# Routing the last group of pass 1 four tokens a round in a one-core mixture-of-experts and attention block

## The chip, the core and the metric

The kernel runs on one core of one Trainium2 chip. The metric is the device time of one execution in microseconds (us). Three executions of the kernel before took 1083.24, 1079.94 and 1079.8 us; the median is 1079.94 us.

## The reference

The input is 32 sequences of 256 rows with 128 channels, 8192 rows in all. Three steps change it in place:

```
x = x + 0.5 * ffn(layernorm(x))      # pass 0
x = x + attn(layernorm(x))
x = x + 0.5 * ffn(layernorm(x))      # pass 1, the same weights

ffn:  logits = x @ Wg + bg                    # 8 experts, softmax, the two best are kept
      h  = gelu(x @ W1[e] + b1[e])            # 128 -> 512
      eo = h @ W2[e] + b2[e]                  # 512 -> 128
      out = sum over the two experts of probability * eo
attn: 16 heads of 8 channels, each row looks at itself and the 8 rows before it
```

## The kernel before

The rows are four groups of 2048. A group is 128 partitions with 16 rows each, and the text calls these 16 the tokens of a partition. Groups 0 to 3 are routed in pass 0, and as groups 4 to 7 again in pass 1, so that **group 7** is the last one routed.

Routing one group goes as follows. The scalar engine (ACT) normalises its rows into `xn_r`. TensorE (PE) transposes them through a PSUM bank, ACT copies the transposed rows back to SBUF, and PE multiplies them with `Wg` to get the logits. VectorE (DVE) finds the two best experts of each token (`route`), PE counts ranks (`rank`), and DVE makes the destination slot of each row. For the four groups of pass 0 the transposes go in *quads*: four tokens fill one of two whole banks (4 and 5), ACT copies 512 columns at once into `xnT_p`, and PE then makes four logits (`turn_quad`, `quad_logits`, `copy_turned`). For the four groups of pass 1 they go in *pairs*: `make_logits` uses one half bank (`turn_bank`) for two tokens a round, in nine rounds, and each round's transposes wait until ACT has emptied that half bank. The reason for two forms is that `xnT_p` and bank 4 belong to attention's preparation of queries, keys and values while pass 1 begins, and bank 6 to attention's scores.

Next, GpSimd (POOL) scatters the rows of a group to DRAM, sorted by expert, with 32 indirect writes, one for each token and choice (line 579). In pass 1 they go in eight **bursts** of four, and GpSimd waits for each burst to land before it goes on. A quarter of the group (two bursts) needs its high halves (`hi`, ACT line 670), its low halves (line 1035) and its gates (line 1046) on DVE.

The sorted rows are worked off in seven **parts**: 0 to 3 are the four groups of pass 0, part 4 is groups 4 and 5, part 5 is group 6, part 6 is group 7. A part is a run of **tiles** numbered through the kernel: part 4 has tiles 96 to 135, part 5 tiles 136 to 159, part 6 tiles 160 to 183. The first 15 (part 4: 31) tiles of a part are wide (256 rows), the others narrow (128). For each tile the SyncE queue loads transposed rows (line 466), PE multiplies up (line 949), ACT applies gelu (line 756), PE multiplies down (line 966), DVE scales the result into one of four `y_sb` buffers (line 1412, called the tile's y here; DVE's n-th instruction of this line is tile n - 1), and GpSimd scatters it to `y_pairs` (line 596, two indirect writes for a wide tile, one for a narrow one). DVE's y of tile n + 4 waits for the scatter of tile n. A part may be loaded only when all rows of its group have landed (line 460), and after SyncE has cleared the ends of the expert regions with eight writes (line 453). The results are added to the rows in `combine` (lines 1126 and 1128), from `y_in`, which SyncE loads (line 496).

On each engine five streams (routing `r`, experts `e`, attention `a`, its preparation `p`, high and low halves `h`; on GpSimd `s` and `y`, on SyncE `t` and `y`) are merged by a written string of letters, one letter a step: `take_turns(PE_ORDER, r=routes(), e=experts(), a=attends(), p=prepares())`. These strings set all order in the kernel; each engine executes its own string in sequence, and semaphores tie the engines together.

## Time and profile before

| what | us |
|---|---|
| median of three executions (lowest, highest) | 1079.94 (1079.8, 1083.24) |
| the profiled execution: its own time | 1078.9 |
| its span, from the first to the last instruction | 1077.2 |
| PE busy | 879.2 (82%) |
| GpSimd busy | 664.1 (62%) |
| DVE busy | 644.6 (60%) |
| ACT busy | 500.3 (46%) |

Busy shares are averages over stages of very different kind. DVE is nearly always busy from about 400 to 680 us, where attention stands; from 800 us on the experts fill PE and DVE does little. Mean granted TensorE clock over the span is 0.93 of full speed. A wait is to be read from its stage: the rows of the section below are from the last third of the span.

### The profile page before, as it was taken

To read this page: it belongs to the slowest core of one execution; us is meant where nothing else is said; L and a number is where in the kernel's file an instruction comes from. 1 tells how busy PE (TensorE), PEld (TensorE's weight loads), DVE (VectorE), ACT (ScalarE), POOL (GpSimd) and SP (SyncE) were. 2 spreads that over 40 slices of the span, in tenths; PEclk is the share of its full clock that TensorE was granted. 3 is DMA by queue.
4 is the path that set the end of the run, shared out by engine and by line. 5 is a ranking of instruction groups with operands and counts; after the bars stand their busy time and mean duration, and the time that the engine had idled before them with its cause. 6 is when DMAs were issued, how large, how long until landed. Compare 5 with 4: busy or idle time off the path is not lost. (4 is left out here: it accounts for less than half of the span.)

```text
span 1077.2 us, 22506 instructions
## 1 busy us (share of the span) xinstructions
PE 879.2 (82%) x6345; PEld 739.0 (69%) x6345; DVE 644.6 (60%) x1309; ACT 500.3 (46%) x1215; POOL 664.1 (62%) x593
## 2 busy tenths in 40 slices
PE   3426997999898999988989649898967959973994
PEld 3425886888677877877778546687856857862883
DVE  5757265233587988988879989687951601300332
ACT  4443644565243737456364145645325525431442
POOL 3376777767787773556576466356766665655562
PEclk9999989999898999999999879999987989985997
DMA  8913323642135210351122211322222224632773
GB/s 284 262 61 77 89 68 81 162 88 73 50 87 134 54 42 18 97 115 33 34 59 33 92 58 36 54 53 70 55 55 63 64 69 86 157 104 57 170 208 132
DMA packets 170344, 96.44 MB, mean 90 GB/s; under 512 B 137696, under 2 KB 154390, under 8 KB 169332
## 3 DMA queue, kind: packets, MB, share of 16 engines
q1 hardware_dynamic: 152276, 59.29, 23.9%
q0 software_dynamic: 17952, 35.71, 10.6%
q8 instruction: 60, 0.98, 0.4%
q14 instruction: 56, 0.46, 0.1%
HBM read 25.77 MB, written 52.35 MB: 73 GB/s over the span
## 5 line engine op out<-in xcount | busy, mean ns | idle before, releaser
L596 POOL DMA_INDIRECT y_pairs<-y_sb,tile_ids x305 | 354.2, 1161 | 227.1 <-issue 141.6
L756 ACT ACTIVATE h_f<-bank,b_cols 128x256 f32<-128x256 f32 (+1 forms) x736 | 264.2, 438 | 312.7 <-PE bank L949 306.9
L579 POOL DMA_INDIRECT x_sorted<-hl,slots_all x256 | 301.3, 1177 | 172.0 <-issue 82.8
L966 PE MATMUL bank<-w_sb,h_f 128*128 x2440 | 338.6, 291 | 1.8 <-ACT h_f L756 1.8
L966 PEld LDWEIGHTS bank<-w_sb,h_f 128*128 128x128 f32 x2440 | 301.5, 199 | 21.4 <-issue 3.1
L949 PE MATMUL bank<-xsT,w_hl 128*128 128x256 f16 (+1 forms) x2208 | 249.2, 264 | 27.0 <-DMA xsT<-x_sorted 24.8
L949 PEld LDWEIGHTS bank<-xsT,w_hl 128*128 x2208 | 196.4, 102 | 56.5 <-issue 32.8
L1412 DVE TENSOR_TENSOR y_sb<-bank,tile_ids 128x256 f32<-128x256 f32 (+1 forms) x184 | 68.9, 376 | 265.4 <-PE bank L966 202.6
L960 PE MATMUL bank<-b_hl,ones_b 64*128 x184 | 48.8, 265 | 59.9 <-DVE y_sb L1412 59.5
L960 PEld LDWEIGHTS bank<-b_hl,ones_b 64*128 64x128 f16 x184 | 17.0, 93 | 97.6 <-issue 94.0
L1197 DVE TENSOR_TENSOR prod<-score,qkv 128x2304 f32<-128x2304 f32 x32 | 81.6, 2550 | 0.2
L1151 DVE TENSOR_TENSOR prod<-qkv 128x2304 f32<-128x2304 f32 x32 | 81.4, 2552 | 0.2
L867 PE MATMUL bank<-prod,ident 128*128 128x256 f32 x288 | 70.3, 396 | 2.6 <-DVE prod L1197 2.5
L854 PE MATMUL bank<-prod,ident 128*128 128x288 f32 x256 | 64.6, 409 | 0.4 <-DVE prod L1151 0.4
L685 ACT COPY qkv<-bank 128x384 f32<-128x384 f32 (+1 forms) x96 | 41.3, 450 | 50.4 <-PE bank L840 28.7
L867 PEld LDWEIGHTS bank<-prod,ident 128*128 128x128 f32 x288 | 56.1, 201 | 11.1 <-DVE prod L1197 3.0
L854 PEld LDWEIGHTS bank<-prod,ident 128*128 128x128 f32 x256 | 48.5, 192 | 14.9 <-DVE prod L1151 1.5
L1035 DVE TENSOR_TENSOR hl<-xn_r,hl 128x1024 f16<-128x1024 f32 x24 | 29.3, 1223 | 46.1 <-ACT hl L670 46.0
L670 ACT CAST hl<-xn_r 128x1024 f16<-128x1024 f32 x24 | 24.9, 1044 | 67.6 <-DMA x_sorted<-hl,slots_all 67.6
L840 PE MATMUL bank<-wqkv,xnT_p 128*128 128x384 f32 x128 | 48.8, 509 | 3.6 <-ACT qkv L685 3.5
L614 ACT ACTIVATE xn_r<-x_sb,shift_r,rstd_r 128x128 f32<-128x128 f32 x96 | 39.0, 486 | 10.7 <-DVE shift_r L1022 10.7
L840 PEld LDWEIGHTS bank<-wqkv,xnT_p 128*128 128x128 f32 x128 | 22.3, 194 | 18.4 <-ACT qkv L685 10.5
(159 smaller groups left out, 842.1 us busy)
## 6 DMA issues: line engine op xcount, KB each, us to landing
y_in<-y_pairs SPq DMA_DIRECT2D x28, 512.0 KB, 5.0
x_sorted<-no_rows SPq DMA_DIRECT2D x7, 720.0 KB, 9.0
y_pairs<-y_sb,tile_ids POOLq DMA_INDIRECT x305
x_sb<-in_L_attn_x SPq DMA_DIRECT2D x4, 1024.0 KB, 6.6
x_sorted<-hl,slots_all POOLq DMA_INDIRECT x256
x_sorted<-no_rows SPq DMA_DIRECT2D x56, 72.0 KB, 1.6
out<-x_sb SPq DMA_DIRECT2D x3, 1024.0 KB
xsT<-x_sorted SPq DMA_TRANSPOSE x184
```

The lines of the kernel that those rows point to most:

```text
L579: pool.indirect_dma_start(out=x_sorted[p], out_offset=bass.IndirectOffsetOnAxis(ap=slots_all[:, at:at + 1], axis=0), in_=hl[:, c % 2, i // ...
L596: pool.indirect_dma_start(out=y_pairs, out_offset=bass.IndirectOffsetOnAxis(ap=tile_ids[:, t.n % IDS, i, 0:1].bitcast(U32), axis=0), in_=y ...
L756: ins = act.activation(h_part(t, b)[:, k, :], bank[h_banks.uses[u][0]][:, k * t.slots:(k + 1) * t.slots], ACT.Gelu, bias=b1_cols[:, bass.d ...
L840: pe.matmul(prep_bank[k % PREPS][:, 0:3 * D], xnT_p[:, k - RADIUS, 1:1 + P], wqkv[:], start=True, stop=True).then_inc(qkv_done, 1)
L854: ins = pe.matmul(score_bank[c % 2][:, 0:JH * W * HEADS].rearrange("p (n h) -> p n h", h=HEADS), ident[:], products[:, :, d, :], start=(d ...
L867: ins = pe.matmul(score_bank[c % 2][:, 0:JH * D].rearrange("p (j d) -> p j d", d=D), ident[:], prod[:, c % 2, :, w, :], start=(w == 0), st ...
L949: ins = pe.matmul(dst, w1_flat[:, bass.ds((e * HC + c) * (2 * P) + ws * P, P)], slots_of(t)[:, s], start=(n == 0), stop=(n == 2))
L960: pe.matmul(into, ones_b2[:], b2_hl[:, bass.ds(e * D, D)].rearrange("k (o d) -> k o d", o=1) .to_broadcast([2 * B2_LO, t.halves, D]), star ...
L966: ins = pe.matmul(into[:, half, :], h_part(t, c // t.per)[:, c % t.per, half * P:(half + 1) * P], w2_flat[:, bass.ds((e * HC + c) * D, D)] ...
L1151: ins = dve.tensor_tensor(prod[:, prod_of[c]], q_ap.to_broadcast([P, JH, W, D]), windows(lo, D), ALU.mult)
L1197: dve.tensor_tensor(prod[:, c % 2].rearrange("p j w (h d) -> p j w h d", d=DK), score[:, lo:lo + JH].rearrange("p j w (h o) -> p j w h o", ...
L1412: dve.tensor_tensor(y_sb[:, t.ring, 0:t.halves], y_bank(t), tile_ids[:, t.n % IDS, 0:t.halves, 1:2] .to_broadcast([P, t.halves, D]), ALU.m ...
```

## The change

Group 7 gets the quad form. `by_quads(q)` is true for groups 0 to 3 and for the last one; `quad_no` numbers its quads after those of pass 0. Its logits and ranks go to bank 6 and not to bank 5; its transposes go through banks 4 and 5, its transposed rows into `xnT_p`. It waits for what held these before: the projections of all groups (`qkv_done`, `qkv_ready`), the slots of group 6 and the last attention addition. The nine steps of `make_logits(7)` become eight steps of `turn_and_weigh(7)`, and ACT's eight copies become four. All five order strings are new.

```diff
-    "rrrrrrrrrrrrrrrrrrerrrrrrrrreeeeeeeeeeeeeeeeeeeeeeeeeeeeeeeeeeeeeerreeeeeeeerrrrrreeeeeeeeeeeeeeeeeeeeeeeeeee"
+    "rrrrrrrrrrrrrrrrrrerrrrrrrrreeeeeeeeeeeeeeeeeeereereeeeeeeeeeeeerrreeeeeeeeeeeerreeeeeeeeeeeeeeeeeeeeereeeee"
...
+        def by_quads(q):
+
+            return q < G or q == 2 * G - 1
+
+        def quad_no(q, i):
+            return min(q, G) * QUADS + i
+
         def logit_bank(q):
-            return bank[6][:, 0:J * E] if q < G else bank[5][:, 2 * P:2 * P + J * E]
+            return bank[6][:, 0:J * E] if by_quads(q) else bank[5][:, 2 * P:2 * P + J * E]
 
         def rank_bank(q):
-            return bank[6][:, J * E:(2 * J + 1) * E] if q < G else bank[5][:, 0:(J + 1) * E]
+            return bank[6][:, J * E:(2 * J + 1) * E] if by_quads(q) else bank[5][:, 0:(J + 1) * E]
...
             def copy_turned(q):
-                if q < G:
-                    act.wait_ge(logits_made, q)
+                if by_quads(q):
+                    if q < G:
+                        act.wait_ge(logits_made, q)
+                    else:
+                        act.wait_ge(qkv_done, G * KV)
                     for i in range(QUADS):
-                        act.wait_ge(quads_turned, q * QUADS + i + 1)
+                        act.wait_ge(quads_turned, quad_no(q, i) + 1)
...
             def turn_quad(q, i):
-                n = q * QUADS + i
-                pe.wait_ge(norm_r.xn_ready, 2 * n + 2)
+                n = quad_no(q, i)
+                pe.wait_ge(norm_r.xn_ready, q * PAIRS + 2 * i + 2)
+                if q >= G and i == 0:
+                    pe.wait_ge(slots_ready, q)
+                    pe.wait_ge(qkv_ready, G * KV)
...
             def quad_logits(q, i):
                 if q and i == 0:
                     pe.wait_ge(slots_ready, q)
-                pe.wait_ge(quads_ready, q * QUADS + i + 1)
+                if q >= G and i == 0:
+                    pe.wait_ge(attn_added, G * CH)
+                pe.wait_ge(quads_ready, quad_no(q, i) + 1)
...
-                yield from turn_quad(0, 0)
-                for i in range(QUADS):
-                    if i + 1 < QUADS:
-                        yield from turn_quad(0, i + 1)
-                    yield from quad_logits(0, i)
+                def turn_and_weigh(q):
+                    yield from turn_quad(q, 0)
+                    for i in range(QUADS):
+                        if i + 1 < QUADS:
+                            yield from turn_quad(q, i + 1)
+                        yield from quad_logits(q, i)
+
+                yield from turn_and_weigh(0)
...
                 for q in range(G, 2 * G):
-                    yield from make_logits(q)
+                    yield from turn_and_weigh(q) if by_quads(q) else make_logits(q)
                     yield from rank(q)
```

The new strings show best as instructions. First PE, where group 7 is routed, in the kernel before: L814 are the transposes of a pair, L808 its logits, L949 the up-projection of tile 119, L960 and L966 the down-projection of tile 118 (ISA rows are address registers).

```order
L949 ISA
L949 MATMUL bank<-xsT,w_hl 128x256
L808 MATMUL bank<-wg_sb,xnT_r 128x8 x2
L814 MATMUL bank<-ident,xn_r 128x128 x2
L808 MATMUL bank<-wg_sb,xnT_r 128x8 x2
L814 MATMUL bank<-ident,xn_r 128x128 x2
L960 ISA
L960 MATMUL bank<-b_hl,ones_b 128x256
L966 ISA
L966 MATMUL bank<-w_sb,h_f 128x128 x2
L966 ISA
L966 MATMUL bank<-w_sb,h_f 128x128 x2
```

The same place on PE in the kernel after: L797 are the transposes of a quad, L808 its four logits, L967 the up-projection of tile 125, L978 the down-projection of tile 124.

```order
L967 ISA
L967 MATMUL bank<-xsT,w_hl 128x256
L808 MATMUL bank<-wg_sb,xnT_p 128x8 x4
L797 MATMUL bank<-ident,xn_r 128x128 x4
L808 MATMUL bank<-wg_sb,xnT_p 128x8 x4
L797 MATMUL bank<-ident,xn_r 128x128 x4
L808 MATMUL bank<-wg_sb,xnT_p 128x8 x8
L978 ISA
L978 MATMUL bank<-b_hl,ones_b 128x256
```

The nine pair rounds stood among tiles 118 to 120. Now the first two quads are turned inside tiles 120 and 121, and the rest stands in one piece behind the up-projection of tile 125; the rank of group 7, which was inside tile 122, is inside tile 126.

On GpSimd, from group 6's last burst to the end, before (L579 are scatters of sorted rows, four to a burst; L596 scatters of results):

```order
L579 DMA x_sorted<-hl,slots_all 18688x144 x4
L596 DMA y_pairs<-y_sb,tile_ids 16384x128 x12
L579 DMA x_sorted<-hl,slots_all 18688x144 x4
L596 DMA y_pairs<-y_sb,tile_ids 16384x128 x13
L579 DMA x_sorted<-hl,slots_all 18688x144 x12
L596 DMA y_pairs<-y_sb,tile_ids 16384x128 x24
L579 DMA x_sorted<-hl,slots_all 18688x144 x4
L596 DMA y_pairs<-y_sb,tile_ids 16384x128 x9
L579 DMA x_sorted<-hl,slots_all 18688x144 x12
L596 DMA y_pairs<-y_sb,tile_ids 16384x128 x45
```

And after (L586 and L603 are the same lines), again from group 6's last burst on:

```order
L586 DMA x_sorted<-hl,slots_all 18688x144 x4
L603 DMA y_pairs<-y_sb,tile_ids 16384x128 x11
L586 DMA x_sorted<-hl,slots_all 18688x144 x16
L603 DMA y_pairs<-y_sb,tile_ids 16384x128 x26
L586 DMA x_sorted<-hl,slots_all 18688x144 x12
L603 DMA y_pairs<-y_sb,tile_ids 16384x128 x9
L586 DMA x_sorted<-hl,slots_all 18688x144 x4
L603 DMA y_pairs<-y_sb,tile_ids 16384x128 x43
```

Group 6's last burst moves from before tile 119's scatter to before tile 126's. Of group 7's eight bursts one stood before tile 125, three before 136, one before 148 and three before 154; now four stand before 136, three before 149 and one before 156.

On DVE, where part 5 begins, before (L1412 the y of tiles 127 to 135 and on; L1035, L1039 and L1046 the low halves, row numbers and gates of group 7's third and fourth quarter):

```order
L1412 TENSOR_TENSOR y_sb<-bank,tile_ids 128x128 x9
L1035 TENSOR_TENSOR hl<-xn_r,hl 128x8x128
L1039 COPY hl<-row_ids 128x8
L1046 COPY hl<-gates 128x8
L1412 TENSOR_TENSOR y_sb<-bank,tile_ids 128x256 x4
L1035 TENSOR_TENSOR hl<-xn_r,hl 128x8x128
L1039 COPY hl<-row_ids 128x8
L1046 COPY hl<-gates 128x8
L1412 TENSOR_TENSOR y_sb<-bank,tile_ids 128x256 x6
L1126 TENSOR_TENSOR x_sb<-y_in,x_sb 128x512
```

And after (L1430 is the y; L1144 and L1146 add the results of group 4's rows, L1053, L1057 and L1064 are the quarters):

```order
L1430 TENSOR_TENSOR y_sb<-bank,tile_ids 128x128 x6
L1144 TENSOR_TENSOR x_sb<-y_in,x_sb 128x512
L1146 TENSOR_TENSOR x_sb<-y_in,x_sb 128x512
L1144 TENSOR_TENSOR x_sb<-y_in,x_sb 128x512
L1146 TENSOR_TENSOR x_sb<-y_in,x_sb 128x512
L1430 TENSOR_TENSOR y_sb<-bank,tile_ids 128x256 x2
L1053 TENSOR_TENSOR hl<-xn_r,hl 128x8x128
L1057 COPY hl<-row_ids 128x8
L1144 TENSOR_TENSOR x_sb<-y_in,x_sb 128x512
L1146 TENSOR_TENSOR x_sb<-y_in,x_sb 128x512
L1144 TENSOR_TENSOR x_sb<-y_in,x_sb 128x512
L1146 TENSOR_TENSOR x_sb<-y_in,x_sb 128x512
```

The additions of the first group's results, which stood behind the y of tiles 145 and 147, now stand before the y of tiles 136 and 138, and group 7's third quarter, which stood before tile 136's y, stands before tile 138's.

## Rows read from the trace of the kernel before

**Rows 1.** Windows by stage (us): busy of each engine, clock, DMA share.
```profile
core 0: us, PE busy (x) PEld busy (x) DVE busy (x) ACT busy (x) POOL busy (x), PEclk, DMA share, GB/s
677.00:800.50 123.50, 107.20 (x786) 92.09 (x786) 94.63 (x150) 56.32 (x123) 71.65 (x55) 0.94 0.27 58
800.50:888.80 88.30, 68.28 (x566) 59.50 (x564) 29.15 (x105) 39.71 (x105) 55.50 (x57) 0.88 0.25 65
966.00:990.00 24.00, 3.77 (x25) 3.24 (x23) 0.29 (x1) 1.14 (x4) 11.98 (x13) 0.58 0.24 64
```

**Rows 2.** The chain that ended last, where parts 5 and 6 meet.
```profile
961.62 0.96 POOL x_sorted L579
...
981.62 2.29 DMA x_sorted<-hl,slots_all
```

**Rows 3.** SyncE: its wait for group 7's rows, and the clearing writes before.
```profile
SPq L460 <- DMA x_sorted<-hl,slots_all: 11.3, 1, 11.3
963.86 8.72 SPq L453 DMA_DIRECT2D x_sorted<-no_rows  x8
```

**Rows 4.** Timeline of GpSimd, 883 to 985 us: start, duration, idle before.
```profile
883.38 0.97 POOL L579 DMA_INDIRECT x_sorted<-hl,slots_all  x1 [0.30 <-issue]
...
906.74 0.99 POOL L596 DMA_INDIRECT y_pairs<-y_sb,tile_ids  x1 [4.17 <-DMA x_sorted<-hl,slots_all]
...
938.58 0.99 POOL L596 DMA_INDIRECT y_pairs<-y_sb,tile_ids  x1 [3.19 <-issue]
939.87 0.98 POOL L596 DMA_INDIRECT y_pairs<-y_sb,tile_ids  x1 [0.30 <-issue]
...
984.89 0.99 POOL L596 DMA_INDIRECT y_pairs<-y_sb,tile_ids  x1 [2.31 <-DMA x_sorted<-hl,slots_all]
```

**Rows 5.** Timeline of DVE, attention's end and part 4's tiles.
```profile
793.40 1.22 DVE L1035 TENSOR_TENSOR hl<-xn_r,hl 128x1024 f16<-128x1024 f32 x1 [6.84 <-ACT hl L670]
...
799.66 0.87 DVE L1243 TENSOR_TENSOR x_sb<-bank,x_sb 128x256 f32<-128x256 f32 x2 [3.55 <-PE bank L886]
...
806.55 0.42 DVE L1412 TENSOR_TENSOR y_sb<-bank,tile_ids 128x256 f32<-128x256 f32 x1
...
834.14 0.43 DVE L1412 TENSOR_TENSOR y_sb<-bank,tile_ids 128x256 f32<-128x256 f32 x1
...
867.28 0.29 DVE L1412 TENSOR_TENSOR y_sb<-bank,tile_ids 128x128 f32<-128x128 f32 x1 [4.08 <-DMA y_pairs<-y_sb,tile_ids]
871.64 0.29 DVE L1412 TENSOR_TENSOR y_sb<-bank,tile_ids 128x128 f32<-128x128 f32 x1 [4.07 <-DMA y_pairs<-y_sb,tile_ids]
...
880.96 0.29 DVE L1412 TENSOR_TENSOR y_sb<-bank,tile_ids 128x128 f32<-128x128 f32 x1 [1.49 <-PE bank L966]
```

**Rows 6.** PE busy in windows: lines L814, L808 (pairs), L784, L793 (quads).
```profile
800.50:834.20 33.70, 4.30 (x16) 3.01 (x16) 0.80 0.23 62
800.50:834.20 33.70, 6.02 (x32) 6.04 (x32) 0.80 0.23 62
120.00:150.00 30.00, 2.07 (x16) 1.81 (x16) 0.84 0.28 72
120.00:150.00 30.00, 5.40 (x32) 5.31 (x32) 0.84 0.28 72
```

**Rows 7.** DVE timeline in part 5; the load of `y_in` (the page's DMA issues).
```profile
896.31 0.42 DVE L1412 TENSOR_TENSOR y_sb<-bank,tile_ids 128x256 f32<-128x256 f32 x1 [1.44 <-PE bank L966]
899.81 0.43 DVE L1412 TENSOR_TENSOR y_sb<-bank,tile_ids 128x256 f32<-128x256 f32 x1 [3.08 <-PE bank L966]
...
910.11 1.23 DVE L1035 TENSOR_TENSOR hl<-xn_r,hl 128x1024 f16<-128x1024 f32 x1 [2.86 <-ACT hl L670]
...
y_in<-y_pairs SPq DMA_DIRECT2D x28, 512.0 KB, 5.0
```

**Rows 8.** Timeline of PE at part 6's first tiles (24, then 12 matmuls).
```profile
989.87 4.74 PE L949 MATMUL bank<-xsT,w_hl 128*128 128x256 f16 x24
...
996.64 1.47 PE L949 MATMUL bank<-xsT,w_hl 128*128 128x256 f16 x12
```

More of the change, by code:

```diff
@@ L95 @@
[L95 removed]
+    "sssssyyyyysyyysyyyyyyyyyysyyyyyysyyyyyyyyyysyyyyyyyyysysyyyysyyyyyyyyyyyyysyyssyyyyyyyyyyyyyyyyyyyssyssssyyssy"
+    "yyyyyyyyyyssssssssyyysyyyysyyyyyyyysyysyysyyyyysyyyysyysyyyyyyyyyyssssyyyyyyyyyyyyysssyyyyyyysyyyyyyyyyyyyyyyy"
     "yyyyyyyyyyyy"
```

46 lines of the change are left out of this document (22 added, 24 removed).

## The prediction

> **What bounds the kernel now.** I read first a table of windows by stage, then the chain that ended last, then the timelines of GpSimd and DVE at the places where the chain changes engine. The windows show that three stages follow attention's heavy stretch. Until attention's end at 800.5 us PE is 87% busy (107.2 of 123.5) and DVE 77%. From there to 888.8 PE is busy 68.3 of 88.3. Between 966 and 990 PE does almost nothing: 3.8 of 24 us, at a granted clock of 0.58 [rows 1]. The chain shows what that last gap is: GpSimd's last three bursts of group 7, and the landing of the last one [rows 2]. SyncE waits 11.3 us for them, after the 8.7 us in which it clears region ends [rows 3]. So part 6 starts when group 7's last burst has landed, at 984.9 [rows 4], and everything behind that is a fixed run of experts. The question is when that last landing comes in the new order.
>
> That time has two pieces: when tile 135, the last of part 4, is done (880.96 in [rows 5]), and how long GpSimd and PE then need to the last burst: 984.89 - 880.96 = 103.9 us.
>
> **The change part by part.** All sums are made against the profiled execution: 1078.9 us of its own, 1077.2 of it span. The median of the three runs is 1.04 higher; I add that at the end.
>
> *(a) To attention's end.* The new PE order has one and a half more tiles ahead of the last attention addition (tile 116 is finished, tile 117 is up). A tile takes 899.81 - 896.31 = 3.5 us where nothing hinders [rows 7], so this adds 5.2 to an engine that is 87% busy. Five of group 6's pair rounds now stand ahead of the y of tile 96. A round in group 7 has (4.30 + 6.02) / 8 = 1.3 us of PE work [rows 6]; 5 x 1.3 = 6.5, of which I count half, 3.3, since the other half can lie under gelu waits. Against this, DVE's wait of 6.84 us at 793.4 goes [rows 5]: it waited for high halves, and these for the fourth of group 6's bursts, which now has fewer bursts stacked ahead of it on GpSimd, since they are spread over tiles 99 to 126. Together +1.7. Ends: -5.1 if the wait goes and only a third of the 5.2 shows and no round, +8.5 if the wait stays.
>
> *(b) From attention's end to tile 135.* Four things.
> The tiles already done: -5.2.
> The routing itself. From the y of tile 116 (806.55) to that of tile 119 (834.14) are 27.6 us for three tiles that need 10.5, so 17.1 us went to routing [rows 5]. PE's work in it was 4.30 + 6.02 = 10.3 us, hence 6.8 were waits between a pair's transposes and ACT's copy. A whole group in quads took 2.07 + 5.40 = 7.5 us of PE in pass 0 [rows 6]. New cost 7.5, plus some 1.2 for the two copies that the last logits still wait for: 8.7 instead of 17.1, or -8.4. By then normalisation lies five tiles back, so that its wait is covered; if the cover is gone, up to 6.8 comes back.
> The burst that stood before tile 125 goes behind tile 135. It made DVE wait 4.08 and 4.07 us for a free `y_sb` buffer [rows 5]: -8.2.
> Group 6's last burst moves to before tile 126 and will hold a buffer in the same way, but GpSimd is less behind there: half of that, +4.1. DVE's plan of part 6 (line 1307 on) moves from among wide tiles to among narrow ones, which follow each other faster: +2.9, my estimate from a y spacing of 3.5 for wide tiles [rows 7] and of 1.9 for narrow ones, (880.96 - 871.64) / 5 [rows 5].
> Sum: -5.2 - 8.4 - 8.2 + 4.1 + 2.9 = -14.8. Ends: -21.8 (no new hold) and -6 (the burst's hold merely moves and a routing wait stays). Tile 135 thus comes 13 us earlier.
>
> *(c) From tile 135 to the last landing.* Here the same change takes back what it gave. Before, GpSimd had seven bursts and 33 result scatters in this stretch (15 wide tiles twice, and three narrow). A scatter takes 939.87 - 938.58 = 1.29 us. From 883.38 to 984.89 are 101.5; less 33 x 1.29 = 42.6 and one idle spell of 3.2, seven bursts took 55.7, or 7.96 each [rows 4]. After, there are eight bursts and 35 scatters before the last one has landed: +7.96 and +2.58.
> On the Trainium skill's page "DMA: Bandwidth & Descriptors" (section on the anatomy of one SWDGE DMA) the completion of a GpSimd DMA is a fixed cost of about 2 us. The waits behind bursts, 2.31 and 4.17 us [rows 4], keep to this only where no other traffic runs. By that rule a burst would be four issues and 2 us, an estimate of about 7.1, and the sum 0.9 lower. The mean of this stretch is used.
> Then DVE's order holds PE in part 5. Group 7's last quarter stands before the y of tile 140, as before, but ACT makes its high half behind tile 142's gelu, where it was tile 141's; DVE already waited 2.86 there [rows 7], and PE cannot use its single result bank until the y is done. One tile stage more: +3.5. The additions of group 4's rows stand before tiles 136 and 138 and need loads that take 5.0 us [rows 7]; I count them at nothing, since GpSimd is then still in its four bursts and the ring of `y_sb` would stop PE anyway. Without this cover they cost up to 5.
> Sum +14.0. Ends: +8 (the burst alone; PE and GpSimd overlap the rest) and +20 (both holds, and a last burst that meets SyncE's clearing writes).
>
> *(d) Part 6.* PE's first 24 matmuls there took 4.74 us, where 12 later take 1.47 [rows 8], that is 1.8 lost after the idle gap with its low clock. The gap shrinks by about half: -1.0, between -1.8 and 0. Part 6 itself is unchanged in work.
>
> ACT's eight copies become four of twice the width, all beside PE's work: nothing. In pass 0 and attention 0 to 2 the strings differ too, but the tokens ahead of each attention step on DVE, which is full there, are the same or differ by a step or two: nothing, with ends of -4 and +5.
>
> Total: 1078.9 + 1.7 - 14.8 + 14.0 - 1.0 = 1078.8, and with the 1.04 to the median 1079.8; I say 1080.
>
> **The rivals.**
> *Faster: the tail is not PE's or DVE's matter.* If the holds at tiles 138 and 140 lie wholly under GpSimd's bursts, and DVE's wait at 793.4 goes without a new one, (a) is -3, (b) -17 and (c) +10.5: about -11, or 1069. For it speaks that GpSimd is 10 us behind DVE at tile 136 (906.74 in [rows 4] against a y at 896.31 in [rows 7]); against it, that each hold sits in front of a single result bank.
> *Slower: the eighth burst decides.* GpSimd is the only path to part 6. With three bursts in a row before tile 149 (3 x 7.96 = 24 us) the four `y_sb` buffers run out, after two wide and two narrow tiles (2 x 3.5 + 2 x 1.9 = 10.8 us), so PE stands some 13 us, and cannot make that up, as the narrow tiles behind need GpSimd too. It decides as soon as tile 135 gains less than the 10.5 us of the additional burst and scatters. With a gain of 8 in (a) and (b), (c) at +17 and no clock gain the time is 1089. For it: the holds of 4.1 us that one burst made [rows 5]. Against: before, three bursts in a row also stood there, at tile 154.
> *Slower: the change doesn't do what it says.* The quads wait for ACT, whose normalisations now stand singly between gelus; the 6.8 stays, tile 135 gains 6, and the time is 1087.
> *Slower from early on:* group 3's last burst stands three tiles later on GpSimd, and DVE waits for it in attention 1: up to +5, 1085.
>
> **How the numbers follow.** Three runs differ by 0.3%, so a measurement tells 0.3% (3.2 us) from no change at best; "same" is 1076.7 to 1083.2. My forecast, no change, has 0.36; within it the range is that band. The faster rival has 0.32. The slower ones have 0.18, 0.08 and 0.06, together 0.32. The bounds of (a) to (d) taken half way give 1068 to 1092, and leave about 0.1 on each side.
>
> **What would show it.** In the changed kernel: (b) is right if the y of tiles 116 to 126 come 3.5 us apart, with one gap of some 9 us where quads stand, and if tile 135's y comes near 868. (c) is right if GpSimd has eight bursts and 35 scatters behind tile 135 and the last lands near 985; DVE should wait for ACT's high halves before the y of tiles 138 and 140. (a) is wrong if attention's last addition is off 802 by more than 6 us. If part 6's load is before 978 or after 992, the forecast is wrong.

## The result, and the profile after

The changed kernel takes 1098.33 us (median of 10 runs, 1091.88 to 1106.54), the kernel before 1079.87 in the same series: a ratio of 1.0176, 95% interval 1.0144 to 1.0207. Forecast were 1080 and a range up to 1092, so it is 1.4 to 2.1% slower where no change was forecast. Ratios compare fast runs alone; of all runs below, three of e7's eight were slow. The profiled execution took 1103.54 us, 5 more than the median, with a span of 1101.8. So the stages below add up to a loss of 24.6 us where the medians differ by 18.5.

Windows by stage, first of the kernel before, then of the changed one. They run from DVE's first score of attention 1, 2 and 3 (line 1172, now 1190) to attention's last addition, then to tile 135's y, then to the load of tile 160 with which part 6 begins. The columns are those of [rows 1].

```profile
406.00:529.70 123.70, 115.69 (x764) 93.82 (x763) 109.47 (x163) 71.96 (x171) 64.07 (x46) 0.97 0.26 62
529.70:664.70 135.00, 104.19 (x642) 83.88 (x641) 120.26 (x207) 57.21 (x138) 83.27 (x63) 0.89 0.20 56
664.70:800.50 135.80, 119.50 (x835) 100.97 (x834) 104.13 (x170) 62.63 (x136) 78.99 (x59) 0.95 0.25 55
800.50:881.20 80.70, 68.28 (x566) 59.50 (x564) 29.10 (x105) 39.71 (x105) 50.58 (x52) 0.89 0.25 64
881.20:984.60 103.40, 72.82 (x615) 63.05 (x615) 16.30 (x37) 35.81 (x98) 61.39 (x63) 0.86 0.42 104
```

```profile
402.70:537.00 134.30, 122.13 (x804) 99.88 (x803) 109.70 (x163) 68.18 (x164) 71.57 (x51) 0.95 0.27 61
537.00:686.80 149.80, 106.90 (x595) 81.78 (x594) 125.00 (x220) 62.61 (x148) 89.04 (x69) 0.79 0.17 51
686.80:824.90 138.10, 124.37 (x874) 104.40 (x873) 102.20 (x157) 58.76 (x130) 79.68 (x61) 0.95 0.26 56
824.90:892.50 67.60, 62.21 (x528) 54.72 (x526) 27.89 (x103) 37.58 (x97) 43.01 (x43) 0.92 0.27 66
892.50:1009.90 117.40, 78.59 (x624) 67.19 (x624) 22.38 (x47) 36.08 (x98) 68.98 (x71) 0.83 0.51 121
```

Attention 1 is 10.6 us longer and attention 2 14.8. Attention 3 is 2.3 longer, the way to tile 135 13.1 shorter, the rest up to part 6 14.0 longer. What lies ahead of attention 1 is 3.3 shorter, part 6 itself 0.7. That is the 24.6 us between the two spans, and the loss begins in attention 1, which ends 300 us before PE turns group 7's first quad at 837.

In attention 1 DVE is busy for the same time, 109.5 and 109.7 us, so nearly all of the 10.6 is waiting. In attention 2 it is busy 4.7 longer (the end of group 6's statistics and its first low half, which stood in attention 3, are among it, and group 4's last low half, which stood in attention 1) and waits 10.1 longer. The rows of the waits, from the timelines of the changed kernel: DVE's low halves (line 1053) and additions (1144), ACT's high halves (680), then the transposes' copy behind one of them, and PE's logits behind that copy.

```profile
416.90 1.23 DVE L1053 TENSOR_TENSOR hl<-xn_r,hl 128x1024 f16<-128x1024 f32 x1 [4.43 <-ACT hl L680]
461.19 0.69 DVE L1144 TENSOR_TENSOR x_sb<-y_in,x_sb 128x512 f32<-128x512 f32 x1 [3.44 <-DMA y_in<-y_pairs]
524.55 1.23 DVE L1053 TENSOR_TENSOR hl<-xn_r,hl 128x1024 f16<-128x1024 f32 x1 [4.89 <-ACT hl L680]
591.18 1.22 DVE L1053 TENSOR_TENSOR hl<-xn_r,hl 128x1024 f16<-128x1024 f32 x1 [4.59 <-ACT hl L680]
644.84 1.23 DVE L1053 TENSOR_TENSOR hl<-xn_r,hl 128x1024 f16<-128x1024 f32 x1 [5.87 <-ACT hl L680]
...
415.82 1.05 ACT L680 CAST hl<-xn_r 128x1024 f16<-128x1024 f32 x1 [6.99 <-DMA x_sorted<-hl,slots_all]
590.11 1.04 ACT L680 CAST hl<-xn_r 128x1024 f16<-128x1024 f32 x1 [8.10 <-DMA x_sorted<-hl,slots_all]
591.06 0.37 ACT L671 COPY xnT_r<-bank 128x256 f32<-128x256 f32 x1
643.76 1.04 ACT L680 CAST hl<-xn_r 128x1024 f16<-128x1024 f32 x1 [11.81 <-DMA x_sorted<-hl,slots_all]
...
591.48 0.81 PE L823 MATMUL bank<-wg_sb,xnT_r 128*128 128x8 f32 x3 [6.86 <-ACT xnT_r L671]
```

A high half goes into the `hl` buffer from which a burst two quarters earlier is read, so ACT waits until that burst has landed. At 590 us it waits 8.10 us for group 4's last burst; behind it stand the copies of group 5's transposes, so PE's logits of group 5 wait 6.86, and DVE's low half waits 4.59. That last burst began at 529 us before and begins at 582 now: group 4's routing is some 30 us later on DVE, the bursts follow it, and they went from one run ahead of tile 76's scatter to places among tiles 82 to 85. ACT's waits for landings, from the views of waits of before and after (engine, line, releaser: us in total, times, longest):

```profile
ACT hl L670 <- DMA x_sorted<-hl,slots_all: 82.0, 13, 15.6
```

```profile
ACT hl L680 <- DMA x_sorted<-hl,slots_all: 114.2, 20, 15.6
```

In attention 3 the wait of 6.84 us at 793.4 in [rows 5] is gone, and one of 7.06 has come, for the same burst (the fourth of group 6):

```profile
807.05 1.04 ACT L680 CAST hl<-xn_r 128x1024 f16<-128x1024 f32 x1 [7.46 <-DMA x_sorted<-hl,slots_all]
808.00 0.64 ACT L707 COPY oT<-bank 128x256 f32<-128x256 f32 x2
...
809.68 0.42 DVE L1261 TENSOR_TENSOR x_sb<-bank,x_sb 128x256 f32<-128x256 f32 x1 [7.06 <-PE bank L901]
```

Where DVE stood itself before, ACT now stands, with the copies of attention's output (`oT`) behind it, and DVE's addition waits for PE, which waits for these. The end stretch shows DVE waiting for the rows of group 4, for group 7's last quarter and for the ring of `y_sb` (these answer to [rows 7]), PE waiting for tile 137's load and starting part 6 (to [rows 8]), and GpSimd's first burst of group 7 and two landings (to [rows 4]):

```profile
901.01 0.69 DVE L1144 TENSOR_TENSOR x_sb<-y_in,x_sb 128x512 f32<-128x512 f32 x1 [8.50 <-DMA y_in<-y_pairs]
930.40 1.23 DVE L1053 TENSOR_TENSOR hl<-xn_r,hl 128x1024 f16<-128x1024 f32 x1 [6.37 <-ACT hl L680]
940.06 0.42 DVE L1430 TENSOR_TENSOR y_sb<-bank,tile_ids 128x256 f32<-128x256 f32 x1 [5.74 <-DMA y_pairs<-y_sb,tile_ids]
...
904.96 2.74 PE L967 MATMUL bank<-xsT,w_hl 128*128 128x256 f16 x12 [4.15 <-DMA xsT<-x_sorted]
...
1012.97 5.30 PE L967 MATMUL bank<-xsT,w_hl 128*128 128x256 f16 x24 [6.67 <-DMA xsT<-x_sorted]
...
894.64 0.96 POOL L586 DMA_INDIRECT x_sorted<-hl,slots_all  x1 [0.30 <-issue]
929.47 0.99 POOL L603 DMA_INDIRECT y_pairs<-y_sb,tile_ids  x1 [2.32 <-DMA x_sorted<-hl,slots_all]
1008.43 0.99 POOL L603 DMA_INDIRECT y_pairs<-y_sb,tile_ids  x1 [2.45 <-DMA x_sorted<-hl,slots_all]
```

### The profile page after: what moved, and what is told of

It is laid out like the page before. It is cut to its first block, busy times and chain, and to the rows that moved or that the text cites. A ratio compares the mean times of both kernels' runs of the same rounds, so it can differ in the third digit from the quotient of the medians.

```text
span 1101.8 us, 22513 instructions
## 1 busy us (share of the span) xinstructions
PE 884.4 (80%) x6345; PEld 738.3 (67%) x6345; DVE 646.9 (59%) x1309; ACT 499.1 (45%) x1211; POOL 669.6 (61%) x593
## 4 chain that ended last, share of the span: by engine, by line
PE 25%; POOL 11%; DMA 10%; issue 8%; DVE 6%; SPq 2%; ACT 1%; POOLq 0%; ACTq 0%; DVEq 0%
PE bank L984 11%; POOL x_sorted L586 8%; PE bank L967 7%; DMA x_sorted<-hl,slots_all 7%; POOL y_pairs L603 3%; PE bank L869 1%; PE bank L978 1%; PE bank L855 1%; DMA y_pairs<-y_sb,tile_ids 1%; DVE prod L1215 1%; SPq L459 1%; DVE y_sb L1430 1%; SPq L460 1%; PE bank L823 1%; DMA qkv<-y_pairs 1%
## 5 line engine op out<-in xcount | busy, mean ns | idle before, releaser
L603 POOL DMA_INDIRECT y_pairs<-y_sb,tile_ids x305 | 356.8, 1170 | 257.5 <-issue 146.5
L586 POOL DMA_INDIRECT x_sorted<-hl,slots_all x256 | 304.2, 1188 | 160.0 <-issue 79.0
L967 PE MATMUL bank<-xsT,w_hl 128*128 128x256 f16 (+1 forms) x2208 | 252.0, 266 | 43.2 <-DMA xsT<-x_sorted 32.4
L967 PEld LDWEIGHTS bank<-xsT,w_hl 128*128 x2208 | 197.8, 102 | 75.0 <-issue 51.3
L1430 DVE TENSOR_TENSOR y_sb<-bank,tile_ids 128x256 f32<-128x256 f32 (+1 forms) x184 | 69.3, 376 | 274.9 <-PE bank L984 237.6
L978 PE MATMUL bank<-b_hl,ones_b 64*128 x184 | 49.1, 267 | 44.5 <-DVE y_sb L1430 44.5
L978 PEld LDWEIGHTS bank<-b_hl,ones_b 64*128 64x128 f16 x184 | 17.1, 93 | 82.5 <-issue 79.3
L882 PE MATMUL bank<-prod,ident 128*128 128x256 f32 x288 | 67.5, 386 | 2.4 <-DVE prod L1215 1.2
L882 PEld LDWEIGHTS bank<-prod,ident 128*128 128x128 f32 x288 | 54.1, 194 | 10.5 <-DVE prod L1215 3.0
L869 PEld LDWEIGHTS bank<-prod,ident 128*128 128x128 f32 x256 | 48.6, 190 | 14.8 <-DVE prod L1169 0.6
L855 PE MATMUL bank<-wqkv,xnT_p 128*128 128x384 f32 x128 | 52.3, 536 | 7.0 <-ACT qkv L695 7.0
L1053 DVE TENSOR_TENSOR hl<-xn_r,hl 128x1024 f16<-128x1024 f32 x24 | 29.3, 1222 | 42.9 <-ACT hl L680 42.9
```

The source lines that it names most:

```text
L586: pool.indirect_dma_start(out=x_sorted[p], out_offset=bass.IndirectOffsetOnAxis(ap=slots_all[:, at:at + 1], axis=0), in_=hl[:, c % 2, i // ...
L603: pool.indirect_dma_start(out=y_pairs, out_offset=bass.IndirectOffsetOnAxis(ap=tile_ids[:, t.n % IDS, i, 0:1].bitcast(U32), axis=0), in_=y ...
L855: pe.matmul(prep_bank[k % PREPS][:, 0:3 * D], xnT_p[:, k - RADIUS, 1:1 + P], wqkv[:], start=True, stop=True).then_inc(qkv_done, 1)
L869: ins = pe.matmul(score_bank[c % 2][:, 0:JH * W * HEADS].rearrange("p (n h) -> p n h", h=HEADS), ident[:], products[:, :, d, :], start=(d ...
L882: ins = pe.matmul(score_bank[c % 2][:, 0:JH * D].rearrange("p (j d) -> p j d", d=D), ident[:], prod[:, c % 2, :, w, :], start=(w == 0), st ...
L967: ins = pe.matmul(dst, w1_flat[:, bass.ds((e * HC + c) * (2 * P) + ws * P, P)], slots_of(t)[:, s], start=(n == 0), stop=(n == 2))
```

## The experiments

All of them are the changed code, with other order strings. Where a string is put together from two, each engine takes the steps that began ahead of a given time in one kernel's trace, in that kernel's order, and then all steps that are left, in the other's. "The order before" has group 7's nine pair rounds on PE and eight copies on ACT replaced by eight and four steps of the quad form. Ratios are to the kernel before, run on the same chip beside each set (e1 to e4, e5 to e8, e9 to e12, e13 to e16, e17 and e18). On these chips it took 1077.7 to 1080.6 us, so that between sets the ratios tell more than the medians. The stages are those of the windows above, in us, read in each run's DVE timeline (attention 3 up to the start of its last addition, which makes it some 0.4 us shorter); bold is a stage in the new order. Each stage is read from one execution. In the same order it differs by 2 to 4 us between runs: attention 1 takes 134.3, 136.5 and 138.2 in the changed kernel, e3 and e6.

| run | median | ratio (95%) | att. 1 | att. 2 | att. 3 | to tile 135 | to part 6 |
|---|---|---|---|---|---|---|---|
| before | | 1 | 123.7 | 135.0 | 135.3 | 80.9 | 103.7 |
| changed | 1098.3 | 1.0176 (1.0144, 1.0207) | **134.3** | **149.8** | **137.7** | **67.7** | **117.7** |
| e1 | 1075.4 | 0.9957 (0.9933, 0.998) | 125.5 | 133.5 | 136.7 | 78.3 | 102.7 |
| e2 | 1091.1 | 1.0101 (1.0024, 1.0178) | 123.1 | 135.0 | **147.8** | **67.7** | **117.4** |
| e3 | 1093.5 | 1.0127 (1.0078, 1.0176) | **136.5** | **149.6** | 130.7 | 78.3 | 101.0 |
| e4 | 1097.1 | 1.016 (1.0107, 1.0213) | **129.3** | **147.3** | **137.9** | **66.9** | **120.5** |
| e5 | 1095.9 | 1.0152 (1.0101, 1.0203) | 122.8 | **149.5** | **140.8** | **66.1** | **118.6** |
| e6 | 1101.3 | 1.0211 (1.017, 1.0252) | **138.2** | **147.6** | **126.7** | **71.3** | **118.1** |
| e8 | 1075.9 | 0.9972 (0.9944, 0.9999) | 123.6 | 134.9 | 135.2 | 74.1 | 108.7 |
| e9 | 1099.9 | 1.0184 (1.014, 1.0228) | **137.2** | **149.1** | **137.5** | **65.2** | **121.1** |
| e10 | 1099.5 | 1.0174 (1.0131, 1.0217) | **137.4** | **148.7** | **127.7** | **73.6** | **112.8** |
| e11 | 1077.2 | 0.9972 (0.9943, 1.0002) | 124.2 | 133.7 | 134.8 | **72.2** | 109.3 |
| e12 | 1071.6 | 0.992 (0.989, 0.995) | 124.3 | 133.1 | 134.8 | 77.8 | 104.8 |
| e13 | 1097.2 | 1.0159 (1.0123, 1.0196) | **128.9** | **150.1** | **135.3** | **65.3** | **116.1** |
| e14 | 1094.3 | 1.0102 (1.0068, 1.0137) | **129.2** | **151.0** | **130.5** | **73.2** | **113.1** |
| e15 | 1066.6 | 0.9882 (0.9843, 0.9921) | 122.8 | 134.7 | 124.9 | 84.1 | 103.0 |
| e16 | 1087.9 | 1.0058 (1.0029, 1.0086) | 123.9 | 133.3 | 135.3 | 78.2 | **117.0** |
| e17 | 1073.2 | 0.9977 (0.995, 1.0005) | 124.3 | 134.5 | 125.2 | **81.2** | 108.6 |
| e18 | 1074.9 | 0.9962 (0.9945, 0.9979) | 126.8 | 140.8 | 129.8 | 77.8 | 104.1 |

### Which stretch of the order costs the time: e1 to e5

```diff
 the five order strings
-the new order
+e1: the order before throughout
+e2: the order before up to 665 us (attention 3 begins), then the new one
+e3: the new order up to 688 us (attention 3 begins), then the one before
+e4: the order before up to 430 us, then the new one
+e5: the order before up to 540 us (attention 2 begins), then the new one
```

> The code with quads for group 7, but the five order strings of the kernel before (PE without one of group 7's nine rounds, ACT without four of its eight copies). Theory A (the loss arises in attention 1 and 2, where the new order routes group 4 some 30 us later, its bursts come 39 us later, and DVE then waits for high halves): near the kernel before, 1072 to 1082 us, since the quads alone save at most 8 us of routing between tiles 116 and 119. Theory B (the quads themselves cost the time): 1095 or more. Theory C (the order of attention 3 costs it): as A.

> The same code; the order before for all that starts ahead of 665 us in the trace before (attention 3 begins there), and the new order of what is left behind it. Theory A: the 22 us that attention 3 began later do not arise, 1098 - 22 = 1076, between 1071 and 1083. Theory B: 1095 to 1100. Theory C: 1093 to 1100.

> The reverse: the new order up to where attention 3 begins (688 us in the trace after), then the order before of what is left. Theory A: 1080 + 22 = 1102, between 1094 and 1106. Theory B: 1095 or more. Theory C: near 1080.

> The order before up to 430 us (attention 1 has begun, group 4 is not yet routed), then the new order. Theory A: the whole loss remains, 1098 to 1104, since the new order was even 3.3 us ahead at 406 us. A rival to A that puts the loss into pass 0 (group 3's last bursts, which the new order has two and three tiles later): 1080 to 1088. Theory B and C: 1095 to 1102.

> The order before for all that starts ahead of 540 us in the trace before (attention 2 has begun, group 4's eight bursts are out), then the new order. Theory A1 (the early loss is group 4's routing, 30 us later on DVE, and the bursts behind it): attention 3 begins as in the kernel before, near 665 us, and the time is that of the kernel with the order before up to 665, 1087 to 1094. Theory A2 (it is what the new order puts into attention 2 itself: the additions of group 3's rows and the statistics behind them, and ACT's high halves that wait for group 5's bursts): attention 3 begins 8 to 16 us late, and the time is 1094 to 1100.

e1 takes 1075.4 us, 0.4% less than the kernel before: the quads don't cost the time (Theory B falls), the rest of the order does. e4 has the whole loss, so it does not lie in pass 0. e2 missed what was expected of Theory A, 1091.1 us where it said 1071 to 1083, and e3 lies just under its 1094 to 1106. The new order costs 18.1 us against e1 in its first half alone (e3), 15.7 in its second alone (e2), and 22.9 in both: by these medians the two parts share 11 us, but e2's interval alone is 8 us to either side.

The table shows where. Attention 2 has nearly the length that belongs to its own order, whatever stands ahead: it lasts 147 to 151 us in every run with the new order there and 133 to 135 in every one with the order before, but for e18. The stages behind it depend on what came ahead: attention 3 takes 137.7 in the new order when it begins 22 us late and 147.8 when it begins on time, and in the order before 130.7 when it begins 25 us late (e3). e5 settles A1 against A2: with group 4 routed and scattered as before, attention 2 still takes 149.5. So group 4's late routing is the wait at 590 us, but not what makes attention 2 long.

### The waits: e9, e13, e18, e6

e9 moves low halves and additions on DVE; the first of its places (minus is the changed kernel):

```diff
 L1190 TENSOR_TENSOR score<-bank,window_mask 128x288
 L1169 TENSOR_TENSOR prod<-qkv 128x2304
-L1190 TENSOR_TENSOR score<-bank,window_mask 128x288
-L1053 TENSOR_TENSOR hl<-xn_r,hl 128x8x128
-L1057 COPY hl<-row_ids 128x8
-L1190 TENSOR_TENSOR score<-bank,window_mask 128x288
+L1190 TENSOR_TENSOR score<-bank,window_mask 128x288 x2
...
+L1053 TENSOR_TENSOR hl<-xn_r,hl 128x8x128
+L1057 COPY hl<-row_ids 128x8
 L1430 TENSOR_TENSOR y_sb<-bank,tile_ids 128x128
```

> The changed kernel, in which DVE alone is changed in attention 1 and 2: the low halves of group 4's second and third quarter and of group 5's second and third, and the first two additions of group 2's rows, stand some 3 to 9 us of DVE's work later, so that what they wait for has come. In the changed kernel DVE stood 27 us at these six. Theory W (these waits, by an engine that works in order, are what attention 3's late begin consists of): attention 3 begins 10 to 16 us earlier than in the changed kernel, at 671 to 677 us, and the time is 1086 to 1093, as the order of attention 3 takes part of it back. Rival (GpSimd's bursts are the bound, and DVE only stands at the next quarter instead): attention 3 begins within 5 us of 687, the time 1095 to 1102.

The rival: attention 3 begins at 686.9. DVE stands at the next step instead, as its rows in e9 show (an addition behind PE, a tile's y behind its ring, the next quarter's low half):

```profile
528.28 0.42 DVE L1261 TENSOR_TENSOR x_sb<-bank,x_sb 128x256 f32<-128x256 f32 x1 [6.90 <-PE bank L901]
594.73 0.29 DVE L1430 TENSOR_TENSOR y_sb<-bank,tile_ids 128x128 f32<-128x128 f32 x1 [5.55 <-DMA y_pairs<-y_sb,tile_ids]
661.00 1.23 DVE L1053 TENSOR_TENSOR hl<-xn_r,hl 128x1024 f16<-128x1024 f32 x1 [6.61 <-ACT hl L680]
```

e13 has ACT's high halves later too, and one of DVE's low halves a few steps later than in e9; the place of the 8.10 us on ACT (minus is e9):

```diff
-L671 COPY xnT_r<-bank 128x256
-L680 CAST hl<-xn_r 128x8x128
-L671 COPY xnT_r<-bank 128x256 x3
+L671 COPY xnT_r<-bank 128x256 x4
+L680 CAST hl<-xn_r 128x8x128
```

> The changed kernel with DVE's waiting steps later in attention 1 and 2, as in the run that gained nothing, and now ACT too: the high halves of group 4's second and third quarter and of group 5's second quarter stand behind the transposes' copies and projections' copies that stood behind them (they waited 7.0, 3.7 and 8.1 us there for bursts). Theory Q (ACT's place in its order is the cause: while it stands at a high half, PE's pair rounds behind it stand too): attention 3 begins 7 to 15 us earlier than 687 us, and the time is 1086 to 1094. Rival (the quarters of a group follow each other, high half, low half, burst, landing, and routing begins late: the whole chain is late whatever stands behind): attention 3 begins within 4 us of 687, the time 1095 to 1102.

Between the two theories: attention 3 begins at 681.7, 5 us earlier. Attention 1 falls from 134.3 to 128.9 (129.2 in e14, which contains the same moves), half of what it had lost, so ACT's place in its order was part of the cause there. Attention 2 stays at 150.1, and the time, 1097.2, is the rival's.

The moves did not take DVE's waiting out of attention 2; they shifted it. Its window in e13:

```profile
531.60:681.70 150.10, 104.00 (x585) 78.71 (x585) 124.71 (x220) 62.63 (x148) 90.09 (x70) 0.81 0.17 52
```

DVE waits 25.4 us of it, where it waits 24.8 in the changed kernel, 25.2 in e5, 24.2 in e9 and 14.7 in the kernel before. The three longest in e13 are 4.55 us at 544.7 and 6.56 at 655.9 for high halves, and 5.55 at 591.7 for the ring of `y_sb`, that is for a scatter on GpSimd.

e18 asks the other way round, in the order before: group 5's third low half goes ahead of the additions of group 3's rows.

```diff
+L1053 TENSOR_TENSOR hl<-xn_r,hl 128x8x128
+L1057 COPY hl<-row_ids 128x8
 L1144 TENSOR_TENSOR x_sb<-y_in,x_sb 128x512
...
 L1026 BN_STATS stats_p<-x_sb 128x6 x8
 L1032 TENSOR_SCALAR var_p<-stats_p 128x16
-L1053 TENSOR_TENSOR hl<-xn_r,hl 128x8x128
-L1057 COPY hl<-row_ids 128x8
```

> The code with quads and the order before throughout, but on DVE in attention 2 the low half of group 5's third quarter stands ahead of the four additions of group 3's rows and the statistics behind them (8 us of DVE work), not behind them. The work is the same. Theory F (in the order before these additions fill the time until the burst has landed; in the new order they stand behind the wait): DVE waits 5 to 7 us there, attention 2 lasts 139 to 142 us and not 134, and the time is 1078 to 1083. Rival (DVE makes it up, since it has other waits to give): 1073 to 1077.

The wait comes (a row of e18's DVE timeline, and its windows of attention 2 and 3):

```profile
625.46 1.23 DVE L1053 TENSOR_TENSOR hl<-xn_r,hl 128x1024 f16<-128x1024 f32 x1 [5.46 <-ACT hl L680]
...
530.70:671.50 140.80, 102.40 (x646) 81.89 (x645) 120.62 (x207) 56.94 (x138) 85.50 (x66) 0.88 0.19 55
671.50:801.70 130.20, 115.67 (x827) 98.01 (x826) 104.00 (x169) 62.54 (x136) 74.81 (x57) 0.96 0.26 56
```

DVE's work in attention 2 is the same as in the order before (120.6 against 120.3), the stage is 7.3 us longer than in e1, as Theory F said: in that stage, work that fills the time until a burst lands is worth what it fills. In the new order these additions stand 26 to 31 us later, and the first two end where a wait of 5.87 begins. But attention 3 gives 6.9 of it back, and the time is the rival's, 1074.9. Seven us lost in attention 2 do not reach the end here, which fits that the parts of e2 and e3 do not add.

e6 puts bursts of group 6 earlier on GpSimd:

```diff
-L603 DMA y_pairs<-y_sb,tile_ids 16384x128 x16
+L603 DMA y_pairs<-y_sb,tile_ids 16384x128 x12
 L586 DMA x_sorted<-hl,slots_all 18688x144 x4
 L603 DMA y_pairs<-y_sb,tile_ids 16384x128 x4
 L586 DMA x_sorted<-hl,slots_all 18688x144 x4
-L603 DMA y_pairs<-y_sb,tile_ids 16384x128 x4
+L603 DMA y_pairs<-y_sb,tile_ids 16384x128 x8
```

> The changed kernel, with two of group 6's bursts two tiles earlier on GpSimd: the third before tile 109's scatter (not 111's), the fourth before 111's (not 113's). Theory P (ACT stands at a high half until the fourth burst has landed, 7.5 us, and the o-transposes' copies behind it hold attention's fifth addition on DVE, 7.1 us): the wait goes, attention's end is 5 to 8 us earlier, and the time 4 to 8 us shorter, 1090 to 1094. Rival (the additional bursts hold y_sb buffers of tiles 109 to 113 and PE is the bound there): no gain, 1096 to 1102.

ACT's wait falls from 7.46 to 1.41 us, DVE's from 7.06 to nothing, and attention 3 takes 126.7 and not 137.7. This part of Theory P is shown (e10 and e14, which contain the move, have 127.7 and 130.5). The median is 1101.3 all the same, as the rival said. Of the 11 us, 3.6 come back on the way to tile 135 (71.3 against 67.7), and attention 1 happens to be 3.9 longer; the profiled execution (1096 us) was the fastest of six, and why the rest is not in the median stays open.

```profile
799.03 1.04 ACT L680 CAST hl<-xn_r 128x1024 f16<-128x1024 f32 x1 [1.41 <-DMA x_sorted<-hl,slots_all]
```

### The stretch behind tile 135: e8, e16, e7, e11

e8 moves one burst in the order before, as the change did:

```diff
-L603 DMA y_pairs<-y_sb,tile_ids 16384x128 x12
-L586 DMA x_sorted<-hl,slots_all 18688x144 x4
-L603 DMA y_pairs<-y_sb,tile_ids 16384x128 x13
-L586 DMA x_sorted<-hl,slots_all 18688x144 x12
+L603 DMA y_pairs<-y_sb,tile_ids 16384x128 x25
+L586 DMA x_sorted<-hl,slots_all 18688x144 x16
```

> The code with quads and the order strings before, where one character is moved: group 7's first burst goes from before tile 125's scatter to before tile 136's, as the new order has it. By the prediction's sums tile 135 is 6 to 8 us earlier, the burst costs 8 us behind it, and group 7's third high half waits for it: the last landing comes 4 to 8 us later than without the move, 1079 to 1083. Rival (GpSimd is not the bound there, and the two cancel): 1074 to 1077.

The rival: tile 135 comes 5.5 us earlier than in e1 (4.2 of it in the stage ahead of it), the stretch behind it takes 6.0 longer, the time is the same. An eighth burst behind tile 135 costs nothing on balance. e16 then has the new order behind tile 135 alone, without an additional burst there:

```diff
 the five order strings, code with quads
+the order before up to 881 us, then the new one
```

> The code with quads; the order before up to tile 135 (881 us), with group 7's first burst before tile 125, and the new order from there: three bursts before tile 149, additions before tiles 136 and 138, high halves later. By the prediction's (c) without its additional burst (8.0 of 14.0): 6 us more than with the order before throughout, 1079 to 1084. If the additional burst was nothing and all of the 14 us are these places: 1086 to 1091.

It costs 12.5 us against e1 (1.0% by the ratios), and the stretch is as long as in the changed kernel, 117.0. So the order behind tile 135 makes 14 us by itself: the places of the additions, of the high halves and of the later bursts, which e16 does not separate. Three sorts of wait in e16 (DVE, PE, GpSimd between bursts):

```profile
886.60 0.69 DVE L1144 TENSOR_TENSOR x_sb<-y_in,x_sb 128x512 f32<-128x512 f32 x1 [9.25 <-DMA y_in<-y_pairs]
916.61 1.22 DVE L1053 TENSOR_TENSOR hl<-xn_r,hl 128x1024 f16<-128x1024 f32 x1 [7.31 <-ACT hl L680]
...
890.03 2.64 PE L967 MATMUL bank<-xsT,w_hl 128*128 128x256 f16 x12 [3.47 <-DMA xsT<-x_sorted]
...
890.14 0.96 POOL L586 DMA_INDIRECT x_sorted<-hl,slots_all  x1 [5.89 <-DMA x_sorted<-hl,slots_all]
900.22 0.96 POOL L586 DMA_INDIRECT x_sorted<-hl,slots_all  x1 [5.33 <-DMA x_sorted<-hl,slots_all]
```

e7 takes the additions and their 512 KB loads back to where they stood before, in the changed kernel:

```diff
 DVE, SyncE: additions of pass 1 and their loads
-group 4's additions ahead of the y of tiles 136 and 138, loads behind the loads of tiles 136 and 140
+group 4's additions behind the y of tiles 145 and 147, loads behind the loads of tiles 148 and 151
```

> The changed kernel, with pass 1's additions on DVE and their loads on SyncE at the tiles where the kernel before has them (group 4's behind the y of tiles 145 and 147, loads behind tile 148's). The prediction counted them at nothing, since GpSimd's bursts and the four y_sb buffers would stop PE anyway: then tile 136 is some 4 us earlier, tile 142 is not, and the time is 1096 to 1100. Rival (the 512 KB loads delay the load of tile 137, and DVE's wait of 8.5 us for them holds PE's one result bank, and the rest of part 5 inherits it): tile 142 and the end are 4 to 7 us earlier, 1091 to 1094.

The median of all its eight runs is 1093.7 us, 4.6 less than the changed kernel's, which would be the rival. But its ratio, 1.0117 (1.0074 to 1.016), has an interval that overlaps the changed kernel's, so e7 by itself decides nothing. The stage is read in e10 and e14, which contain the same move and e6's: 112.8 and 113.1 us, where e9 and e13 without them have 121.1 and 116.1. What the prediction counted at nothing is 3 to 8 us in this stretch. Part 6, which now has group 5's additions, gives 4 to 5 of them back: from tile 160's load to the end it takes 96.4 and 95.8 us, where e9 and e13 have 91.4 and 91.6. That the places of the additions cost time to the end of the kernel is not shown.

e11 has the new order only between attention's end and tile 135:

```diff
 the five order strings
+the order before up to 800 us, the new one up to tile 135, then the one before
```

> The code with quads; the order before up to attention's end (800 us), the new order from there to tile 135, and the order before from there, with group 7's first burst before tile 136. By the prediction's (b) without its 5.2 us for tiles done earlier, tile 135 is 8 us earlier than in the kernel before, at 873; by the moved burst, which by itself changed nothing, GpSimd's last landing then follows with 3 to 6 us: 1070 to 1075. Rival (GpSimd is the bound and did not become free earlier): 1075 to 1080.

That stretch is 6.1 us shorter than in e1, the next one 6.6 longer: the rival again. What the new order gains ahead of tile 135 and what the additional burst costs behind it are two ends of one exchange.

### All moves together, and a faster order: e10, e14, e12, e15, e17

```diff
 the new order
+e10: the moves of e9, e6 and e7
+e14: the moves of e13, e6 and e7
 the code with quads
+e12: the new order up to 255 us (pass 0), then the one before
+e15: e12, and group 6's fourth burst directly behind its third
+e17: e15, and the new order between attention's end and tile 135
```

> The changed kernel with all three sets of moves: DVE's waiting steps later in attention 1 and 2, two of group 6's bursts two tiles earlier, and pass 1's additions and their loads at the tiles where the kernel before has them. If the loss consists of these waits, the time is 1076 to 1086. If the parts do not add, since what is saved early is waited for later on GpSimd, 1088 to 1096.

> As the run before this one, and with two of group 6's bursts two tiles earlier and pass 1's additions and their loads at the tiles of the kernel before. Theory Q: 1078 to 1088. Rival: 1093 to 1100, as with the three sets of moves without ACT's.

> The code with quads; the new order up to 255 us, where it was 3 us ahead, and the order before from there. If DVE's lead of 3 us is kept through attention, which DVE fills, 1070 to 1074. If it is lost at the next wait for a burst, 1075 to 1079.

> The fastest order so far (new to 255 us, then the order before), with the fourth of group 6's bursts directly behind the third, before tile 110's scatter. DVE's wait of 6.8 us for the high half behind that burst goes, attention 3 ends 4 to 7 us earlier. If what follows is bound by PE to tile 135, the time is 1066 to 1070; if GpSimd takes it back behind tile 135, as it did in the run with the moved burst, 1070 to 1074.

> The fastest order so far (new to 255 us, then before, group 6's fourth burst behind the third), and in it the new order from attention's end to tile 135, with group 7's first burst before tile 136. If the two stages behind attention have their lengths from the run that had the new order there (72.2 and 109.3 us, against 84.1 and 103.0 in the fastest), the time is 5 us less, 1060 to 1064. Rival (GpSimd does not become free earlier, the two shares only change places): 1065 to 1070.

e10 gives nothing: 1099.5 lies above both of its ranges. e14 gives 4 us by the median (1094.3) and 0.7% by the ratio, 1.0102 (1.0068 to 1.0137), an interval below the changed kernel's. The waits that can be pointed at do not add up to the loss: attention 2 still takes 149 and 151 us.

e12 was to keep the one gain of the new order, in pass 0. Its 1071.6 us are in the range for that, but attention 1 begins at 404.9 us in it, where it begins at 405.5 in e1 and 402.7 in the changed kernel, and its interval overlaps e1's: that the lead is kept is not shown. e15 is faster than both kernels, 1066.6 us, 1.2% below the kernel before. In it GpSimd issues the burst at 768 us and not at 786, ACT waits 0.82 us for it, and DVE's 6.84 us are gone (rows of ACT and DVE in e15):

```profile
777.36 1.05 ACT L680 CAST hl<-xn_r 128x1024 f16<-128x1024 f32 x1 [0.82 <-DMA x_sorted<-hl,slots_all]
780.38 1.22 DVE L1053 TENSOR_TENSOR hl<-xn_r,hl 128x1024 f16<-128x1024 f32 x1
```

Attention 3 is 9.9 us shorter than in e12, the next stretch 6.3 longer, the median 5.0 less; the intervals of the two still overlap. e17 missed both of its ranges (1060 to 1064, 1065 to 1070): 1073.2 us, 6.6 more than e15. The stretch ahead of tile 135 is only 2.9 us shorter than in e15 (81.2 where e11 had 72.2 in the same order), the one behind it 5.6 longer. Again the gain comes back, here with more than it was.

## Why the prediction was wrong

**The step that failed** is the sentence on what lies ahead of attention 3: "the tokens ahead of each attention step on DVE, which is full there, are the same or differ by a step or two: nothing, with ends of -4 and +5." It measured -3.3 ahead of attention 1, +10.6 in it and +14.8 in attention 2, together 22.1 us in the profiled execution; the new order up to there, with the order before behind it, costs 18.1 us by the median (e3 against e1). The count was right for attention 1 (DVE's busy time is 109.5 and 109.7) and 4.7 short for attention 2. Wrong was to price order by work alone: 10.4 of the 10.6 us and 10.1 of the 14.8 are DVE waiting. An engine with the same steps in nearly the same order loses time when what the steps wait for comes later, and the bursts did: group 4's by 39 to 55 us, group 5's by 13 to 19. For attention 1 an experiment shows it in part (e13, e14: half of the loss goes when ACT's waiting steps move); for attention 2 it is argued from the waits and not shown. ACT's 82.0 us of waits for landings, in 13 places of the kernel before, are the row that should have been followed place by place. The rival "slower from early on" had the mechanism and its first place (the wait of 4.43 us for group 3's last burst) but priced it at 5, with a chance of 0.06.

**(a)** was given as 1.7 and the stage measured 2.3, but its own test failed: attention's last addition is at 824, not within 6 us of 802. Its working did not hold either, and the near hit is luck. The wait of 6.84 went, as said, and one of 7.06 came for the same burst. And the order of attention 3 costs 12.5 us when it begins on time (e2), with tile 96's y 8.6 us late behind group 6's rounds, for which 3.3 were counted.

**(b)** was -14.8 and measured -13.1, but what came ahead put tile 135's y at 892 and not near 868. The y of tiles 118 to 123 come 3.5 to 3.9 us apart, the routing is one gap behind tile 123 (the y of 123 to 126 take 20.2 us for three tiles of 3.5, so 9.7 against the 8.7 of the sum plus DVE's 2.9). The term for the moved burst was -8.2; for the same move e8 measured 4.2 in this stage and 5.5 at tile 135.

**(c)** was +14.0 and measured +14.0, and that is luck: its terms were mis-sized and do not add. The additional burst and its scatters were priced at 10.5; alone they make this stretch 6.0 longer and the one ahead shorter, which is nothing on balance (e8). The places of high halves and additions were priced at 3.5 and nothing; with those of the later bursts they make the whole 14 without an additional burst (e16 against e1), and moving the additions, with e6's bursts, takes 3 to 8 of it back in this stretch. Tile 137's load waiting behind `y_in` was seen nowhere in the sum. DVE does wait for high halves before the y of tiles 138 and 140, as the prediction said, 2.13 and 6.37 us, but part 6's load is at 1010, outside its 978 to 992.

**(d)** was -1.0, and from tile 160's load to the end are 91.9 us against 92.6. The reason given is not seen: part 6's first 24 matmuls take 5.30 us, more than the 4.74 of [rows 8].

**The range.** Half way from the forecast to the sum of all upper ends lies 1093.6 us and not the 1092 that the prediction gives; the result lies above both.

What stays open: the waits that ACT and DVE show in attention 2 are real, and one such wait makes the stage longer by about its own size (e18), but moving the waiting steps of DVE and ACT only shifted the waits (e9, e13): DVE's sum stays at 24 to 25 us. Which place in the new order holds the 149 us was not found. No run moved the bursts and scatters on GpSimd alone in attention 2, or PE's order alone, and either could be it.

## What to carry to other kernels

When a new plan reorders all engines, the far stages are no less touched than the edited one: compare, for every step that waits across engines, when its releaser comes, not only which steps stand ahead. A gain ahead of a stretch in which one engine works off a serial list (here GpSimd between tile 135 and part 6) can come back in that stretch, as in e8, e11 and e17. Work that fills a wait of a full engine should stay where it is, but a stage's gain is to be checked at the end of the kernel: e18 lost 7.3 us in one stage and nothing in all. And a change that comes with a new plan should be timed once with the old plan: here the edit alone is 0.4% faster.
